# First attention: one maximum per head pair over two PSUM banks, and an earlier context split

**Profile.** One profiled execution on the slowest core, in us unless ns is written; L12 is line 12 of the kernel. 1 busy time (PEld: TensorE's weight loads), 2 busy tenths in 40 slices (PEclk: granted clock), 3 DMA queues, 4 the chain that ended last, 5 costly groups with the idle time before them and its releaser, 6 DMA issues. The chain is left out here.

```text
span 2534.3 us, 52392 instructions
## 1 busy us (share of the span) xinstructions
PE 2305.5 (91%) x18157; PEld 2086.0 (82%) x18157; DVE 1626.9 (64%) x3971; ACT 1169.8 (46%) x2328; POOL 1191.3 (47%) x1176
## 2 busy tenths in 40 slices
PE   3699999997269995999999999679999999999999
PEld 2488888886269994888888888679999999999998
DVE  5467666666468874777777776665555555555555
ACT  2355555554157773555655655323333333333332
POOL 4345454443510005888888877533343433333343
PEclk9799999997589998999999999689999999999999
DMA  4555555542256653333333332000000000000001
GB/s 135 133 116 124 115 116 122 116 104 103 92 184 224 236 180 110 83 81 80 84 82 78 85 78 61 10 19 20 12 19 12 19 12 12 19 12 19 12 12 52
DMA packets 140220, 201.84 MB, mean 80 GB/s; under 512 B 43851, under 2 KB 121363, under 8 KB 134419
## 3 DMA queue, kind: packets, MB, share of 16 engines
q1 hardware_dynamic: 120530, 163.72, 24.0%
q0 software_dynamic: 19520, 35.91, 5.3%
HBM read 106.49 MB, written 23.59 MB: 51 GB/s over the span
## 5 line engine op out<-in xcount | busy, mean ns | idle before, releaser
L2031 POOL TENSOR_TENSOR e_hid_s<-e_hid,e_hid_s 128x512 fp32r<-128x512 f32 (+1 forms) x231 | 271.3, 1174 | 548.4 <-ACT e_hid_s L2090 548.4
L2059 DVE TENSOR_TENSOR e_hid<-e_sg,e_ps_u 128x512 f32<-128x512 f32 (+1 forms) x231 | 145.6, 630 | 379.7 <-ACT e_sg L2083 320.7
L884 POOL TENSOR_SCALAR a_prob<-a_prob,a_row_inv 100x361 f32<-100x361 f32 x256 | 305.7, 1196 | 105.4 <-DVE a_row_inv L933 97.6
L2043 DVE SCALAR_TENSOR_TENSOR all_acc<-e_ps_d,e_wt,all_acc 128x256 f32<-128x256 f32 x825 | 343.1, 476 | 1.2 <-PE e_ps_d L61 1.1
L353 DVE TENSOR_REDUCE a_neg_max<-a_ps_e 100x1 f32<-100x361 f32 x512 | 248.9, 527 | 131.0 <-PE a_ps_e L566 126.8
L2090 ACT CAST e_hid_s<-e_hid 128x512 fp32r<-128x512 f32 (+1 forms) x231 | 132.9, 575 | 339.0 <-DVE e_hid L2059 225.1
L61 PE MATMUL a_ps_x<-a_ctx_s,a_wk_s 128*128 128x362 f32 x1152 | 242.3, 347 | 26.2 <-DMA all_lower<-in_lower 18.7
L2083 ACT ACTIVATE e_sg<-e_ps_g 128x512 f32<-128x512 f32 (+1 forms) x231 | 127.7, 553 | 241.4 <-PE e_ps_g L61 241.4
L61 PEld LDWEIGHTS a_ps_x<-a_ctx_s,a_wk_s 128*128 128x128 f32 x1152 | 196.2, 196 | 36.5 <-issue 20.4
L925 DVE TENSOR_REDUCE a_neg_max<-a_ps_s 100x1 f32<-100x361 f32 x256 | 135.6, 530 | 140.4 <-PE a_ps_s L1119 137.6
L61 PE MATMUL a_ps_x<-a_wv_s,a_ctx_s 128*128 128x512 f32 (+3 forms) x960 | 215.5, 360 | 4.2 <-DVE a_kl L986 1.3
(11 more groups left out here) (229 smaller groups left out, 5001.2 us busy)
## 6 DMA issues: line engine op xcount, KB each, us to landing
w_w<-in_w SPq DMA_DIRECT2D x40, 1024.0 KB, 6.6
a_ks<-a_kl SPq DMA_DIRECT2D x256, 90.5 KB, 2.1
a_ks<-a_kt_s SPq DMA_DIRECT2D x256, 90.2 KB, 2.9
a_ctx<-in_ctx POOLq DMA_DIRECT2D x32, 361.0 KB, 4.4
a_ks<-a_kt_s POOLq DMA_DIRECT2D x128, 90.2 KB, 3.1
a_ctx<-in_ctx SPq DMA_DIRECT2D x32, 361.0 KB, 3.4
a_qs<-q_parts SPq DMA_DIRECT2D x96, 100.0 KB, 5.0
fe_w<-in_we SPq DMA_DIRECT2D x17, 384.0 KB, 3.1
```

Of the source, the lines that this page charges most:

```text
L884: nc.gpsimd.tensor_scalar(prob[n % 6][:, 0:NK], prob[n % 6][:, 0:NK], row_inv[:, b % 2, h:h + 1], None, ALU.mult).then_inc(n_ready, 1)
L2031: nc.gpsimd.tensor_tensor(hid_s[q][1][:, 0:cols], hid[q][:, 0:cols], hid_s[q][0][:, 0:cols].bitcast(F32), ALU.subtract).then_inc(hid_low, 1)
L2043: nc.vector.scalar_tensor_tensor(acc[:, t, :], ps_d[k][:, 0:D], wt[p][:, t:t + 1], acc[:, t, :], ALU.mult, ALU.add).then_inc(acc_ready, 1)
L2059: nc.vector.tensor_tensor(hid[q][:, 0:cols], sg[q][:, 0:cols], ps_u[q][:, 0:cols], ALU.mult).then_inc(hid_ready, 1)
```

**Old kernel.**

| | before |
|---|---|
| median of 3 runs | 2543.42 us (2532.78 to 2547.05) |
| profiled execution, own time | 2536.24 us |
| its span | 2534.3 us |
| PE busy | 2305.5 us (91%) |
| DVE busy | 1626.9 us (64%) |
| ACT busy | 1169.8 us (46%) |
| POOL busy | 1191.3 us (47%) |
| mean granted TensorE clock | 0.951 |

**Reference program.**

```python
x = x + attention0(layernorm(x), ctx, ctx)          # then feed-forward 0, attention 1, feed-forward 1

def attention0(Q, K, V):
    q = split_heads(Q @ Wq.T + bq)                  # [32, 16, 100, 16]
    k = split_heads(K @ Wk.T + bk)                  # [32, 16, 361, 16]
    v = split_heads(V @ Wv.T + bv)
    attn = softmax(einsum('bhqd,bhkd->bhqk', q, k) / 4)
    return merge_heads(einsum('bhqk,bhkd->bhqd', attn, v)) @ Wo.T + bo
```

**Change tried.** The two PSUM banks of the maximum scores become one tile of two banks. TensorE fills both for a head pair and signals once; VectorE takes both maxima with one operation and signals once; the next pair waits for that. On ScalarE the context's high part is copied in step 0 instead of step 2, ahead of the copy of the keys. On GpSimd the split stands ahead of the second half of the maximum rows, and the bias add stands behind the stacking of the low keys.

```diff
-        ps_e = [m.ps(f"ps_e{j}") for j in two]
+        ps_e2 = m.ps("ps_e", (P, 1024))
+        ps_e = [ps_e2[:, j * 512:(j + 1) * 512] for j in two]
...
 # GpSimd, for each b
                     load_ctx(pool, b + 4)
+                if exists(b + 3):
+                    split_ctx(b + 3)
                 if exists(b):
                     load_max(b, 1)
+                if exists(b + 2):
+                    stack_k_low(b + 2)
                 if exists(b - 1):
...
                     add_bo(b - 1)
-                if exists(b + 2):
-                    stack_k_low(b + 2)
-                if exists(b + 3):
-                    split_ctx(b + 3)
                 if exists(b + 1):
                     load_max(b + 1, 0)
...
 # VectorE
-            def reduce(b, h):
-                n = b * H + h
-                dve.wait_ge(e_done, n + 1)
-                if b >= 2 and h % PAIRS == 0:
-                    dve.wait_ge(m_split, 2 * (b - 2) + h // PAIRS + 1)
-                nc.vector.tensor_reduce(neg_max[:, b % 2, h:h + 1], ps_e[n % 2][0:S, 0:NK], AX.X, ALU.max,
+            def reduce(b, pair):
+                dve.wait_ge(e_done, b * PAIRS + pair + 1)
+                if b >= 2 and pair % 4 == 0:
+                    dve.wait_ge(m_split, 2 * (b - 2) + pair // 4 + 1)
+                heads = ps_e2[0:S, :].rearrange("p (j n) -> p j n", j=2)
+                nc.vector.tensor_reduce(neg_max[:, b % 2, 2 * pair:2 * pair + 2], heads[:, :, 0:NK], AX.X, ALU.max,
                                         negate=True).then_inc(max_ready, 1)
...
                     if exists(b + 1):
-                        reduce(b + 1, 2 * s)
-                        reduce(b + 1, 2 * s + 1)
+                        reduce(b + 1, s)
...
 # ScalarE, for each b and step s
+                    if s == 0 and exists(b + 3):
+                        split_ctx(b + 3)
                     if s < 2 and exists(b + 2):
                         k_upper(b + 2, s)
...
-                    if s == 2 and exists(b + 3):
-                        split_ctx(b + 3)
...
 # TensorE
-            def for_max(b, h):
-                n = b * H + h
-                if n >= 2:
-                    pe.wait_ge(max_ready, n - 1)
-                nc.tensor.matmul(ps_e[n % 2][0:S, 0:NKE], qs[b // 2 % 2][0:96, h, b % 2 * S:b % 2 * S + S],
-                                 ks[b % 3][0:96, h // 2, 0:NKE], start=True, stop=True).then_inc(e_done, 1)
+            def for_max(b, pair):
+                n = b * PAIRS + pair
+                if n >= 1:
+                    pe.wait_ge(max_ready, n)
+                for j in two:
+                    ins = nc.tensor.matmul(ps_e[j][0:S, 0:NKE],
+                                           qs[b // 2 % 2][0:96, 2 * pair + j, b % 2 * S:b % 2 * S + S],
+                                           ks[b % 3][0:96, pair, 0:NKE], start=True, stop=True)
+                ins.then_inc(e_done, 1)
...
-                        for_max(b + 1, 2 * s)
-                        for_max(b + 1, 2 * s + 1)
+                        for_max(b + 1, s)
```

More of the change, by code:

```diff
@@ L357, in split_max @@
                 n = 2 * b + half
-                dve.wait_ge(max_ready, b * H + half * PAIRS + PAIRS)
+                dve.wait_ge(max_ready, b * PAIRS + half * 4 + 4)
                 if n >= 2:
```

**After the run.** Change in run time: +0.54%.

The changed kernel takes 2554.51 us, the median of 14 runs (2546.54 to 2560.19), against 2541.61 us for 14 runs of the kernel before (2532.78 to 2547.05). The ratio is 1.0054, with a 95% interval of 1.0040 to 1.0067: slower by some 13 us. The profiled execution took 2555.52 us (span 2553.7 us). The forecast was 2537 us, a little faster. The time lies near the upper end of the stated range, 2519 to 2556 us, and moved the other way.

The account below looks back on a forecast made before the run. The prediction took TensorE to bound the first attention, held longest by the maximum rows' DMA at batch turns. A 22 us gain less a 16 us reduction cost gave about 6 us, so 2537 us, within 2519 to 2556.

Parts of the forecast that it names:

- this way to slower: First attention: exposed reduction costs 38 us, only 11 us of wait returns, 2570 us; slower by over 0.5%: chance 0.20.
- What bounds the stage: First attention: TensorE has most work, stopped longest at batch turns by the maximum rows' DMA, 0.68 us a batch.
- The gain from moving the context split: GpSimd, batch turn: maximum rows leave about 1.0 us sooner, winning up to 0.68 us a batch, 22 us.
- The cost of the pair reduction: TensorE between matmul pairs: waiting for the whole 0.9 us reduction adds 0.5 us a batch, 16 us.
- two or three steps: Steps of each batch with little TensorE work between pairs; 0.2 us of new waiting claimed at each.
- The sum: Whole kernel: 22 us gained less 16 us lost, about 6 us faster, 2537 us.
- thin steps: Batch steps where TensorE has little other work between two pairs of maximum matmuls; forecast 0.2 us new at each.
- VectorE's saved time: VectorE, pair reduction with one start instead of two: time saved is off the path, nothing counted for it.

**Why the prediction was wrong.**

**The main cause of the outcome is the pair reduction, by its length: TensorE may not start the next pair of maximum matmuls until all 0.91 us of it are done.** The changed kernel takes 1.0054 (1.0040 to 1.0067) of the time before. With the pair reduction alone, and the context split where it was, it took 1.0033 (1.0007 to 1.0058); with the moved split alone 0.9998 (0.9978 to 1.0018); and with the whole change but the reduction over half of the columns, 0.53 us instead of 0.91 us, it took 0.9976 (0.9956 to 0.9996). The shorter reduction was not run with one operation a head, as before, so how much of this last gain any shortening would bring is not separated. In the changed kernel and with the pair reduction alone the last three batches of the stage took 34.3 us, with the move alone and with the shorter reduction 28.5 and 29.2 us. The prediction did name this way to slower, with the reduction exposed and only part of the wait won back, and gave slower by over 0.5% a chance of 0.20.

- **What bounds the stage.** The prediction took TensorE, with a wait for the maximum rows at the turn of each batch. That is right for the kernel before.
- **The gain from moving the context split, forecast at 22 us: this step failed by most.** With the move alone the time was 0.9998 of before, and the interval leaves room for some 6 us. The prediction took the whole wait for the maximum rows as won if they leave 1.0 us sooner. In the changed kernel they leave 0.46 us sooner in the batch compared, as GpSimd then waits 0.47 us for ScalarE's copy of the rows, and the time from issue to landing is left, 1.6 to 4.6 us with the split moved alone (1.6 to 5.1 us before). With that move alone TensorE's matmuls waited 10.8 us for the rows between 115 and 570 us, instead of 16.9, and a new wait for the stacked keys took 2.3 us.
- **The cost of the pair reduction, forecast at 0.5 us a batch: mis-sized.** The duration of the pair reduction was right (0.9 us estimated, 0.908 us measured), and so was the mechanism; two pairs with little between them start 1.58 us apart, where 1.5 was estimated. In the total it cost less than the 16 us forecast: with the pair reduction alone the kernel lost 0.33%, some 8 us, and the sum below says why. TensorE's own batch, though, grew by more than 0.5 us: without a wait for the rows it went from 14.6 to 15.5 us, 0.9 us. Counted from a batch's first score matmul, the lag behind an undisturbed batch of the kernel before grows in five places: 0.09 us at the first value projection (step 3), 0.28 us at the second (step 4), 0.48 us at the output transposes (step 6), 0.74 us at the output projection (step 7), and 0.9 us at the next batch's first maximum matmul. The prediction counted two or three steps. It missed step 4, where the output's division comes later on VectorE behind the longer operation, and the turn to the next batch.
- **The sum: this step failed too.** Gain and cost were added as if each were paid by itself. They meet at the same place. In the kernel before, the rows came late in some batches and not in others: a batch took 14.6 us where TensorE did not wait for them, up to 18.6 us otherwise, and 15.38 us on the mean. The pair reduction makes TensorE itself take 15.5 us in nearly every batch, and most of that lateness is hidden behind it: with the pair reduction alone, and GpSimd's order untouched, the wait for the rows falls from 16.9 to 3.1 us, and an earlier departure has little left to win. So the 0.9 us costs a mean of 0.24 us a batch (15.38 to 15.63), 6.9 us over 28 batches. The run with the shorter reduction shows it from the other side: TensorE's quickest batch fell to 14.1 us, its wait for the rows rose to 18.5 us, and the mean was still 15.18 us. That the rows keep a pace of their own, whatever TensorE does, fits these numbers but was not tried by itself.
- **Not in the sum: the end of the stage, 5.5 us in the profile.** The first of the last three batches still has maxima to take, for the last batch, but no keys to project, so that it has more thin steps: it takes 14.44 instead of 13.00 us. Then the granted clock reads 0.52 (close to the lower of the two levels, 1.2 GHz) for 4 us, and 0.63 and 0.80 in the next two stretches of 4 us; before that TensorE had been busy 14.2 of 16 us, and then 2.7 of 4 us, with a wait of 0.89 us for the last batch's maximum rows. The last 96 small matmuls take 4.12 us instead of 2.28 us. The profile with the pair reduction alone shows the same. With the shorter reduction in the last batch alone the clock stayed at 1.00 and the three batches took 28.5 us, though TensorE, at the same place in its work, had been busy 15.5 of 16 us and then only 2.5 of 4 us. With two reductions behind one another under the same lock the batches were slower still (16.4 us) and the last batch had its full reductions, but TensorE was busy 13.9 of 16 and then 3.3 of 4 us, without that wait, and the clock stayed at 1.00 (30.3 us). So neither the slow batches with the full reduction nor the short pause alone brought the fall; what does stays open, with one profile of each kernel.
- **VectorE's saved time is off the path: right.** It has 14 us less to do and the kernel is slower.

The batches (6.9 us) and the end of the stage (5.5 us) together make 12.4 us in the profiles. The medians are 13 us apart, but that the two agree so well is in part luck: the profiled execution of the kernel before was 5 us under its median, and the one of the changed kernel 1 us above. The moved split leaves a smaller trace at the start of the stage: TensorE's first wait for the stacked keys was 9.6 to 10.6 us in the six kernels that have it and 8.3 to 8.5 us in the two that have not. What the move is worth behind the pair reduction (1.0054 against 1.0033, with overlapping intervals) stays open.

The Trainium skill, in "Advanced Engine Details and Errata" under "The Read-Write Bubble", says that latency is exposed between instructions, and lists the reading of several PSUM banks with a single instruction among the workarounds. This trace agrees that one operation saves time on VectorE: 0.91 us for the pair in one operation against 0.97 us for two back to back. The Trainium skill, in "Perfetto Trace Analysis" under "Matmuls", asks that independent matmul groups rotate through PSUM banks so that evacuating one overlaps the next group's matmuls. The runs agree and weigh the two: the saving is 0.06 us a step, on an engine that is not the limit, and giving up the rotation adds 0.9 us to a batch of TensorE's own work, on the one that is.

**What to carry to other kernels.**

Merging two operations on the consumer's side saves a start there, but where the two buffers they drain are all there are, it makes the producer wait for the whole of the merged operation; price it on the producer, at every step with little work between two fills, and count what stands behind it in the consumer's queue too. Before adding a gain and a cost, ask whether they sit at the same wait: where two chains meet each round, the later one sets the pace, and only the part of a gain or a cost that outlasts the other chain's lateness is seen. Here 0.9 us of added work a batch cost 0.24 us. Look at the end of a pipelined stage by itself, where waits are no longer hidden and the clock may fall.

**What was not expected of the hardware.**

- In the kernel with two operations under the lock, VectorE's small subtraction of the maxima (100 partitions, 8 elements) took 0.17 us at the median of the stage but up to 0.75 us. In the batch looked at it ran from 395.77 to 396.40 us, while GpSimd issued the DMAs of the low keys until 396.27 us. In the kernel before, a copy of the same size took 0.52 us instead of 0.16 us and ended at 317.77 us, as GpSimd's split ended at 317.75 us. These times suggest that the two engines hold each other up there; it was not tried.
- The DMA of the maximum rows, 3.1 KB each, took 1.6 to 5.1 us from issue to landing in the kernel before (median 2.2 us) between 200 and 500 us. Transfers of keys, queries and context ran in the same stretch; whether they hold it up was not tried.
